# Quantised feed-forward of a decoder: x rounded two groups ahead, up's rounding shared between two engines, scales moved to the output

### What does this kernel compute?

```python
def act_qdq(x):                       # 16 bits, qmax = 32767
    scale = jnp.maximum(jnp.max(jnp.abs(x)) / qmax, 1e-12)
    return jnp.clip(jnp.round(x / scale), -qmax - 1.0, qmax) * scale

x = act_qdq(x)
up = act_qdq(x @ lpbq_dequant(w_up).T)
gate = act_qdq(x @ lpbq_dequant(w_gate).T)
sig = fixed_qdq_u16(jax.nn.sigmoid(gate))     # grid of 1/65536
gate = act_qdq(gate * sig)
o = act_qdq(gate * up)
return o @ lpbq_dequant(w_down).T
...
x = _layernorm(x + _L1_ffn_ref(x, L1_ffn_w_gate, L1_ffn_w_up, L1_ffn_w_down), axis=-1)
```

### Which lines change?

x is rounded two groups ahead of the group that is measured. ScalarE leaves swish's constant on and VectorE subtracts it in the product. ScalarE rounds four groups of up and VectorE the other four (two between the sigmoids' products, one after the maximum of swish is handed over, one after its scale). The scales of up and swish are no longer multiplied into each product: they go into the maximum and into the factor of the hidden values.

```diff
-    UP_EARLY = 5
+    UP_ACT = 4
...
             def round_swish(n):
-                nc.scalar.activation(gate_of(n), gate_of(n), ACT.Identity, bias=magic[:, 0:1], scale=inv_swish[:]).then_inc(swish_shifted, 1)
-                act.wait_ge(swish_shifted, n + 1)
-                nc.scalar.activation(gate_of(n), gate_of(n), ACT.Identity, bias=magic[:, 1:2]).then_inc(swish_rounded, 1)
+                nc.scalar.activation(gate_of(n), gate_of(n), ACT.Identity, bias=magic[:, 0:1], scale=inv_swish[:]).then_inc(swish_rounded, 1)
...
             def round_hidden(n):
...
-                nc.scalar.activation(hidden_of(n), gate_of(n), ACT.Identity, bias=magic[:, 0:1], scale=column_of(inv, A_OUT)).then_inc(hidden_shifted, 1)
+                nc.scalar.activation(hidden_of(n), gate_of(n), ACT.Identity, bias=magic[:, 0:1], scale=inv_both[:]).then_inc(hidden_shifted, 1)
...
             for n in range(NG):
                 sigmoid(n)
-            for n in range(UP_EARLY):
+            for n in range(UP_ACT):
                 round_up(n)
             act.wait_ge(scale_ready, 2)
             for n in range(NG):
                 round_swish(n)
-                if n % 2 == 1 and UP_EARLY + n // 2 < NG:
-                    round_up(UP_EARLY + n // 2)
...
+            def round_up(n):
+
+                steps.then(nc.vector.tensor_scalar(up_of(n), up_of(n), column_of(inv, A_UP), MAGIC, ALU.mult, ALU.add))
+                steps.settle()
+                nc.vector.tensor_scalar(up_of(n), up_of(n), MAGIC, None, ALU.subtract).then_inc(up_rounded, 1)
...
             def multiply(n):
                 dve.wait_ge(swish_rounded, n + 1)
-                dve.wait_ge(up_ready, n + 1)
-                nc.vector.scalar_tensor_tensor(out=gate_of(n), in0=up_of(n), scalar=scale_both[:], in1=gate_of(n), op0=ALU.mult, op1=ALU.mult).then_inc(product_ready, 1)
+                if n < UP_ACT:
+                    dve.wait_ge(up_ready, n + 1)
+                else:
+                    dve.wait_ge(up_rounded, n - UP_ACT + 1)
+                nc.vector.scalar_tensor_tensor(out=gate_of(n), in0=gate_of(n), scalar=MAGIC, in1=up_of(n), op0=ALU.subtract, op1=ALU.mult).then_inc(product_ready, 1)
...
             round_x(0)
+            round_x(1)
             for n in range(NG):
-                if n + 1 < NG:
-                    round_x(n + 1)
+                if n + 2 < NG:
+                    round_x(n + 2)
                 measure(n)
...
             for n in range(NG):
                 swish(n)
+                if n in (2, 4):
+                    round_up(UP_ACT + n // 2 - 1)
...
+            round_up(UP_ACT + 2)
             scales(3, slice(A_SWISH, A_SWISH + 1))
...
             dve.sem_inc(scale_ready, 1)
+            round_up(UP_ACT + 3)
             for n in range(NG):
                 multiply(n)
             steps.settle()
-            nc.vector.tensor_reduce(amax_part[:, A_OUT:A_OUT + 1], amax_piece[:, 1, :], AX_X, ALU.max).then_inc(part_ready, 1)
+            steps.then(nc.vector.tensor_reduce(amax_left[:, 0:1], amax_piece[:, 1, :], AX_X, ALU.max))
+            steps.settle()
+            nc.vector.tensor_tensor(amax_part[:, A_OUT:A_OUT + 1], amax_left[:, 0:1], scale_both[:], ALU.mult).then_inc(part_ready, 1)
             scales(4, slice(A_OUT, A_OUT + 1))
+            steps.then(nc.vector.tensor_tensor(inv_both[:], column_of(inv, A_OUT), scale_both[:], ALU.mult))
+            steps.settle()
             dve.sem_inc(scale_ready, 1)
```

More of the change, by code:

```diff
@@ L2666, in quant_ffn @@
         scale_both = m.sb("scale_both", [128, 1])
+        inv_both = m.sb("inv_both", [128, 1])
         amax_in = m.sb("amax_in", [128, 2, NG * KF])
@@ L2697, in quant_ffn @@
         up_ready = m.sem("up_ready")
+        up_rounded = m.sem("up_rounded")
         sig_steps = m.sem("sig_steps")
@@ L2700, in quant_ffn @@
         swish_ready = m.sem("swish_ready")
-        swish_shifted = m.sem("swish_shifted")
         swish_rounded = m.sem("swish_rounded")
```

### What did one profiled run look like?

One profiled execution on the slowest core, in us unless ns is written; L12 is line 12 of the kernel. 1 busy time (PEld: TensorE's weight loads), 2 busy tenths in 40 slices (PEclk: granted clock), 3 DMA queues, 4 the chain that ended last, 5 costly groups with the idle time before them and its releaser, 6 DMA issues. The chain is left out here.

```text
span 2772.7 us, 49176 instructions
## 1 busy us (share of the span) xinstructions
PE 2162.8 (78%) x19467; PEld 1341.9 (48%) x19467; DVE 1926.9 (69%) x3209; ACT 1381.3 (50%) x2013; POOL 1369.4 (49%) x1035
## 2 busy tenths in 40 slices
PE   3888776776367789999989999999999986774703
PEld 1455455555145556666545555545555454553303
DVE  5564556887455446666648988789888885798576
ACT  1444425554155533333267666666666653431496
POOL 3342344555332100000048898988989888564001
PEclk7899977877578899999989999999999998887856
DMA  5331000000233130000012222222222221000001
GB/s 148 83 89 47 2 2 9 9 9 3 68 94 87 43 89 1 1 1 1 9 55 77 70 77 77 78 70 70 78 77 78 70 70 54 20 9 10 0 0 31
DMA packets 130563, 129.49 MB, mean 47 GB/s; under 512 B 21904, under 2 KB 126112, under 8 KB 127136
## 3 DMA queue, kind: packets, MB, share of 16 engines
q1 hardware_dynamic: 122784, 124.77, 16.0%
q10 hardware_dynamic: 7552, 1.58, 0.3%
HBM read 109.73 MB, written 16.58 MB: 46 GB/s over the span
## 5 line engine op out<-in xcount | busy, mean ns | idle before, releaser
L2249 POOL TENSOR_TENSOR mam_h<-mam_h,mam_c_all 128x1024 f32<-128x1024 f32 x256 | 658.5, 2587 | 89.9 <-DVE mam_h L2321 89.9
L2321 DVE TENSOR_TENSOR_SCAN mam_h<-mam_decay,mam_ps_b 128x1024 f32<-128x1024 f32 x256 | 574.6, 2275 | 102.4 <-PE mam_ps_b L1951 100.4
L1951 PEld LDWEIGHTS mam_ps_b<-mam_diag,mam_duT 64*128 64x128 f32 x4096 | 253.3, 192 | 219.8 <-DVE mam_h L2321 127.1
L2141 ACT ACTIVATE mam_decay<-mam_delta,mam_a_neg 128x508 f32<-128x508 f32 x512 | 331.2, 710 | 29.3 <-DVE mam_h L2321 25.0
L1951 PE MATMUL mam_ps_b<-mam_diag,mam_duT 64*128 64x128 f32 x4096 | 299.2, 289 | 56.0 <-DVE mam_h L2321 44.2
L789 DVE TENSOR_REDUCE at_top<-at_ps_s 128x8 f32<-128x1024 f32 x128 | 156.8, 1225 | 207.4 <-PE at_ps_s L512 207.2
L1970 PE MATMUL mam_ps_y<-mam_h,all_ident 64*64 64x512 f32 x2048 | 254.4, 612 | 10.9 <-POOL mam_h L2249 10.9
L1513 ACT ACTIVATE moe_silu<-moe_ps_g 128x512 f32<-128x512 f32 x144 | 85.9, 597 | 226.8 <-PE moe_ps_g L1456 203.5
L651 ACT ACTIVATE at_e<-at_ps_e 128x1024 f32<-128x1024 f32 x128 | 131.0, 1023 | 115.6 <-PE at_ps_e L512 111.2
L1468 PEld LDWEIGHTS moe_ps_d<-moe_w_down,moe_hidden 128*128 128x128 f32 x1152 | 139.8, 192 | 33.9 <-issue 33.9
L183 POOL TENSOR_TENSOR moe_after_rstd<-moe_after_var,all_minus_half 128x4 f32<-128x4 f32 x8 | 8.1, 1016 | 290.3 <-DVE moe_after_var L178 290.3
(11 more groups left out here) (359 smaller groups left out, 4526.5 us busy)
## 6 DMA issues: line engine op xcount, KB each, us to landing
mam_c_all<-mam_c_rows SPq DMA_DIRECT2D x256, 256.0 KB, 3.4
at_rows<-at_split SPq DMA_DIRECT2D x64, 192.0 KB, 2.9
at_q<-at_rows SPq DMA_DIRECT2D x32, 192.0 KB
at_k<-at_rows SPq DMA_DIRECT2D x32, 192.0 KB
at_q<-at_rows SPq DMA_DIRECT2D x32, 128.0 KB
at_k<-at_rows SPq DMA_DIRECT2D x32, 128.0 KB
all_x_all<-in_x SPq DMA_DIRECT2D x8, 256.0 KB, 4.6
at_q<-at_rows SPq DMA_DIRECT2D x32, 64.0 KB
```

The costliest lines, as they stand in the source:

```text
L1951: last = nc.tensor.matmul(ps_b[:, slot, odd, :, at // 2, x:x + HT], duT[r, d, s % DT, at, :], diag[r, chunk % SLOTS, at, :, :], start=True ...
L2141: last = nc.scalar.activation(decay[:, s % SLOTS, :, n, :, 1:T], src, ACT.Exp, scale=a_neg[:, d, s % DT, st:st + 1])
L2249: nc.gpsimd.tensor_tensor(flat(h[:, slot, :, :, :, :]), flat(h[:, slot, :, :, :, :]), flat(c_all[:, chunk, :, :, :, :]), ALU.mult).then_in ...
L2321: nc.vector.tensor_tensor_scan(row(h[:, s % H_SLOTS, :, :, :, :]), row(decay[:, s % SLOTS, :, :, :, :]), row(ps_b[:, s % 2, :, :, :, :]), ...
```

### What were the times without the change?

| What | Value |
|---|---|
| Median of three runs | 2771.48 us (2769.92 to 2774.62) |
| The profiled execution, its time and its span | 2774.65 us, 2772.7 us |
| Busy over the whole span: TensorE, VectorE, ScalarE, GpSimd | 78%, 69%, 50%, 49% |
| First rounding of x starts, last up product is copied out | 2561.0 us, 2632.9 us |
| Sigmoid passes of ScalarE end | 2675.9 us |
| Scale of swish is ready | 2681.8 us |
| Last maximum of the product ends | 2730.6 us |
| 2580 to 2600: TensorE busy, granted clock | 15.01 us, 0.83 |
| 2600 to 2620: TensorE busy, granted clock | 13.71 us, 0.91 |
| 2640 to 2720: TensorE busy, granted clock | 0.00 us, 0.50 |
| 2740 to 2760: TensorE busy, granted clock | 18.20 us, 1.00 |

### Did it help?

Run time went down by 1.2%.

The changed kernel takes 2739.51 us (2737.4 to 2743.15) beside 2773.05 us for the kernel before in the same comparison; the ratio is 0.9875, with a 95% interval of 0.9858 to 0.9893. The forecast was 2741 us. In the comparison for the last kernel of the experiments' table, one execution of each kernel took 11178.1 and 5844.3 us, far from all others, and these two are left out.

The account below looks back on a forecast made before the run. Each of three stretches had its own bound, with TensorE long in the gate and up products and VectorE bounding the final product. Gains of 19 and 11.5 us summed to 30.5 us, giving 2741 us, range 2736 to 2748.

Parts of the forecast that it names:

- The waits before the transposes: Gate and up products: rounding x two groups ahead removes TensorE's 2.3 us wait from six groups, 13.8 us.
- The clock: Gate and up products: without pauses, matmuls take some 5.5 us a group, about 5.3 us more over seven groups.
- VectorE hides its groups of up behind ScalarE's: Sigmoids: VectorE's up delays swish's scale to about 2687.2 us, hidden because ScalarE finishes its four groups at 2688.6.
- VectorE bounds the products: Product after the sigmoids: eight groups at 3.55 us from 2690.3 end at 2718.7 instead of 2730.6 us.
- The steps added to the output's scale: Small steps added around the product: they take 0.4 us, leaving a gain of 11.5 us there.
- What follows stays: Everything after the product's stretch: no change in its time.
- The way to a slower kernel: Gate and up products: uninterrupted matmuls at half the clock, 10.3 us a group, 18 us longer, about 2778 us; slower: 0.01.

Follow-up runs that it names:

- the last kernel of the experiments' table: Changed kernel with up's groups shared out anew and extra TensorE matmuls, thirteen instead of nine before the down projection: 2727.3 us, ratio 0.9833.

### Why was the prediction right?

The changed kernel is 33.5 us faster than the kernel before (2739.5 against 2773.0 us; 34.3 us by the two profiled spans), and 2741 us had been forecast. The main cause is that TensorE no longer waits for x: VectorE rounds x two groups ahead instead of behind its measuring of the group. That took 23.4 of the 34.3 us. The second cause is that, from swish's scale on, ScalarE no longer sets the pace but VectorE does: 12.7 us. Small steps and the parts around the stretches took back 1.8 us.

- **The waits before the transposes, put at 13.8 us.** Right. In the kernel before, 13.8 us of TensorE's 70.2 us from the first transposes to the last matmul were such waits; in the changed kernel none is left.
- **The clock, put at 5.3 us.** Right in kind, too small. Matmuls of all groups fell from 49.7 to 42.1 us, 7.6 us, because after the first every group runs at a granted clock of 1.00 and takes 5.15 us, where 5.5 had been taken. The forecast read the last two groups, 5.93 us each, as groups without a pause; but the pause from 2617.30 to 2619.60 us stands right ahead of them, and the granted clock in 2620 to 2622 us was 0.50. The one group that had run at 1.00, 5.17 us, was the better guide. The transposes gave 2.0 us more (6.8 to 4.7 us), which the forecast had left out. That it was the pause that cost the clock was shown apart: with extra matmuls put into the pauses of the kernel before, and its waits of 2.3 us kept, the clock stayed at 1.00 from the second group on, the groups took 5.17 us, and the first stretch (from the first rounding of x to that of gate) was 8.1 us shorter. The Trainium skill, in TensorE: Matmul & The Clock Gate, Part 1: The HAM clock gate, says that the throttled state is the default and activity lifts it; by that rule a TensorE without pauses gets the full clock, and the trace agrees, with 1.00 from the second group on. With the order of x changed alone, in the kernel before, the first stretch was 22.6 us shorter, and with that order alone put back in the changed kernel it was 74.4 us again, beside 74.7 before and 51.2 after.
- **VectorE hides its groups of up behind ScalarE's.** Right. Swish's scale came 5.0 us later, counted from the first rounding of gate (51.1 against 46.1 us; 5.5 forecast), and ScalarE was done with its four groups 1.9 us after it. The first product started 54.6 us after gate's first rounding, which is the 54.7 us of the forecast.
- **VectorE bounds the products, put at 3.55 us a group.** Right, and 0.1 us a group too long: product and maximum, 1.75 us each, start anew every 3.45 us. The stretch from gate's rounding to the last maximum is 82.3 us, against 83.1 forecast. The steps added to the output's scale cost 0.4 us, as forecast.
- **What follows stays.** Within its own variation: 40.2 to 40.9 us, where ten profiled executions with nothing put in front of the down projection gave 40.0 to 41.3. The down projection's first group started at a granted clock of 0.50 in both kernels and took 4.7 us in the one and 5.5 in the other.
- **What the forecast did not say** is that the two parts behind the sigmoids cover each other. With swish rounded in two passes again the stretch from gate's rounding to the last maximum grows by 1.6 us, and with all of up back on ScalarE by 3.2 us, though 12.6 us of ScalarE's work returns in the first case and the same in the second. Each alone would have taken ScalarE off the path for most of the stretch.
- **The way to a slower kernel,** uninterrupted matmuls at half the clock, did not come about: the clock was 1.00. (Its price, put at 18 us, comes to 19 by the forecast's own numbers: eight groups at 10.3 us less 49.7 and less 13.8 us.)

The forecast gain was 30.5 us, the two spans differ by 34.3: the first stretch was 4.4 us better than forecast and the second, with the small steps, 0.8, and 0.7 us more ahead of the stretch and 0.7 more at the end gave some of it back. The forecast time, 2741 us, is only 1.5 us off, and that closeness is in part luck: single runs vary by more, since x's first rounding starts anywhere from 2553 to 2567 us.

What was left on the table: in the changed kernel ScalarE still keeps swish waiting for four groups of up while it has room later. With two groups ahead and four between swish's groups, the stretch from gate's rounding to the last maximum fell from 82.3 to 77.3 us. Extra matmuls that keep TensorE at work ahead of the first transposes took another 1.3 us. Ahead of the down projection they showed a gain only when they reached up to its start: from the first rounding of the hidden values to the end it then took 38.8 us, against 40.0 to 41.3 without them. With all three the ratio to the kernel before was 0.9833 (0.9799 to 0.9868).

### What carries over to other kernels?

When the longest engine waits a little for each group, count the wait and also what its clock does after it: here 13.8 us of waits cost about 8 us more in a slower TensorE, and producing one group earlier on an engine with a free slot took both. When one engine feeds another in a pipeline, take work from the feeder only down to the pace of the fed one: of eight passes removed here, one counted, so look for the work ahead of the pipeline's first item. And before moving VectorE's work to an idle GpSimd, look at which VectorE instructions run beside it.

### What did the runs show of the hardware that was not expected?

- After five of six pauses of 2.3 us, between groups of 5 to 7 us of matmuls, TensorE's granted clock fell to 0.50 (four groups at 6.3 to 6.9 us instead of 5.15, the two behind the last pause 11.9 us together instead of 10.3); after one it stayed at 1.00. With the pauses filled by extra matmuls it never fell. It fell too around a pause of 2.8 us before the down projection, behind 8 us of extra matmuls (first group 4.5 us), and not when the pause was filled (2.75 us).
- GpSimd's passes over 1536 fp32 columns held VectorE's `tensor_scalar` (4.83 us instead of 1.01) and two-input product (4.62 instead of 1.75) and left alone the one `tensor_reduce` that met them (1.75). Beside VectorE's, GpSimd's own passes took 2.2 us where they multiply and add, and 4.1 to 4.7 where they subtract; no run shows either by itself.
